# Graph layer on one core: the turn of the keys moved from two steps to four behind their last product

## The chip, the cores and the metric

One core of a Trainium2 chip runs the whole layer in one launch. The metric is the device time of one execution in microseconds (us). TensorE is PE in the rows, its weight load PEld, VectorE is DVE, ScalarE is ACT, GpSimd is POOL, and SyncE's DMA queue is SPq.

## What is computed

The input is a graph of 128 nodes with 768 features each and 4096 edges. A two-layer graph attention network (8 heads, then 1), a linear attention with relu features (12 heads of 64) and a small feed-forward network are added up:

```
xn = layernorm(x)
x  = x + gat(gat(xn, W1, 8 heads), W2, 1 head) + linear_attention(xn, qkv_w, proj_w, proj_mat)
x  = x + gelu(layernorm(x) @ in_weight.T + in_bias) @ out_weight
```

The part that the change touches is in the linear attention: `q` and `k` are the products of `xn` with two 768x768 blocks of `qkv_w` plus a bias; each must be transposed ("turned") before the features `relu(q proj_mat.T)` and `relu(k proj_mat.T)` are taken per head.

## The kernel before, in words

All big products have the 128 nodes as rows. A weight block of 768x768 is one **group** of 6 **steps**; a step is one slab of 128x768 weights (384 KB). `ORDER` (line 36) lists the 20 groups: h0 q k h1 v h2 and so on, so that steps 0 to 5 are head 0, 6 to 11 the queries, 12 to 17 the keys, 18 to 23 head 1, 24 to 29 the values. There are 120 steps.

A step is prepared by four engines in a row. SyncE loads the slab into one of 12 `raw` buffers (line 286; a load waits until the buffer's old slab is done). ScalarE casts it to a rounded `w_hi` (`split_hi`, line 352), VectorE subtracts to get the rest `w_lo` (`split_lo`, line 542), both in rings of 7. TensorE then does three passes in two halves each, six matmuls (line 765): `w_hi` by `xT_hi`, `w_lo` by `xT_hi`, `w_hi` by `xT_lo`. Nine steps (`WHOLE`, line 58: 0 to 4, 28, 41, 46, 63) are done with the unsplit slab and need no cast and no subtraction.

Every engine runs its own loop `for i in range(len(STEPS))`, and tables of numbers say behind which step each small stage stands. The engines do not run in lockstep: ScalarE casts step i+6 in its iteration i (`LEAD_HI`), VectorE subtracts step i+5 (`LEAD_LO`), and TensorE multiplies step i. What holds them together are semaphores.

The keys pass through these places:

- ScalarE, iteration 17: `qk<-acc` (line 451), the copy of the product out of PSUM into `qk`, when step 17 is done.
- TensorE, iteration 19: `turn(qk)` (line 682), six transposes of 128x128 into the PSUM tile `wk`, when the copy is done.
- ScalarE, iteration 19: two copies of 128x384 of the turned keys from `wk` into `qkT` (line 456; the rows name it `scratch`, the tile that it is a part of).
- GpSimd: one memset of `qk` (line 342) behind the turn, for a use in iteration 100.

The queries pass through the same places 6 steps earlier. Around them, for head 0: `scores(0)` on VectorE (line 573, two dot products) in iteration 18; `source_rows(0)` on TensorE (line 793) in iteration 22; on ScalarE `add_scores(0)` (line 382) in iteration 22, `exponent(0)` (line 387) in 24; on VectorE `maximum(0)` (line 587) in 21 and `normalise(0)` (lines 593 and 595) in 22; `turn_att(0)` on TensorE (line 797) in 27. ScalarE's cast of iteration 22 falls out, as step 28 is whole; that of iteration 23 is of step 29.

```
for n, g in enumerate((G_Q, G_K)):
    if i == LAST[g] + QK_TURN:
        pe.wait_ge(qkv_ready, n + 1)
        take_wk(qkT_ready, n + 1)
        turn(qk).then_inc(qkT_psum, 1)
```

Of the kernel before, what the change touches and what calls it, by code (L numbers as in the profile page):

```python
# [44 lines left out]
LAST = [sum(n for _, _, n in GROUPS[:g + 1]) - 1 for g in range(len(GROUPS))]  # L45
# [30 lines left out]
def stages_at(i):  # L76

    return [(name, c) for c, g in CHAINS
            for name, k in (HEAD_AT if c < QKV_AFTER else BESIDE_AT if c < HEADS else TAIL_AT).items()
            if i == LAST[g] + k]  # L80

QK_TAKE, QK_TURN, QK_TURNED, V_TAKE = 0, 2, 2, 3
PAIR_STARTS = (32, 45, 51, 57, 64, 70)
PAIR_AT = dict(zip("pair_features clip features pair_products keep_att pair_num divide".split(), (0, 0, 0, 3, 3, 5, 5)))
CLIPPED = (3, 5)
# [14 lines left out]
def pairs_at(i):  # L102

    return [(name, t) for t, first in enumerate(PAIR_STARTS) for name, k in PAIR_AT.items() if i == first + k]


def build_gps_layer(nc, x, src, dst, w1, w2, qkv, proj, vectors, b1, rows, pm, w_in, b_in, w_out, out):
    ctx = ExitStack()
    with ctx:
# [87 lines left out]
        def blocks(bank):  # L197

            return bank[:, :, 0:HALF]
# [4 lines left out]
        def halves(tile):  # L204
            return tile.rearrange("p (a c) -> p a c", a=2)
# [140 lines left out]
        def _(act):  # L346
            def split_hi(s):
                n = SPLITS_BY[s] - 1
                wait_raw(act, s)
                if n >= PARTS:  # L350
                    act.wait_ge(step_done, NTH_SPLIT[n - PARTS] + 1)
                nc.scalar.copy(w_hi[:, n % PARTS, :], raw_of(s)).then_inc(hi_done, 1)  # L352
# [83 lines left out]
            for i in range(len(STEPS)):  # L436
                if i == ROW_SPLIT_AT:
                    act.wait_ge(rows_landed, 32)
                    nc.scalar.copy(row_parts[:, :], row_sb[:, :]).then_inc(row_hi_ready, 1)
                for name, c in stages_at(i):  # L440
                    if name in stages:
                        stages[name](c)
                for name, t in pairs_at(i):
                    if name in pair_stages:
                        pair_stages[name](t)
                for n, g in enumerate((G_Q, G_K)):
                    if i == LAST[g] + QK_TAKE:
                        act.wait_ge(step_done, LAST[g] + 1)
                        if n:
                            act.wait_ge(qkT_psum, 1)  # L450
                        nc.scalar.copy(halves(qk[:, :]), blocks(acc[BANK[g]])).then_inc(qkv_ready, 1)
                    if i == LAST[g] + QK_TURNED:
                        act.wait_ge(qkT_psum, n + 1)
                        act.wait_ge(count_psum, 1)
                        for a in range(2):
                            last = nc.scalar.copy(qkT[:, 3 * a:3 * a + 3, n, :],
                                                  wk[:, a, 0:HALF].rearrange("p (t n) -> p t n", t=3))
                        last.then_inc(qkT_ready, 1)
                if i == LAST[G_V] + V_TAKE:
                    act.wait_ge(step_done, LAST[G_V] + 1)  # L460
                    for a in range(2):
                        last = nc.scalar.copy(v1[:, a * 6:a * 6 + 6, 0:MD],
                                              acc[BANK[G_V]][:, a, 0:HALF].rearrange("p (h d) -> p h d", d=MD))
                    last.then_inc(qkv_ready, 1)
                if i == AO_HI:
                    act.wait_ge(aoT_psum, 1)
                    nc.scalar.copy(halves(ao_hi[:, :]), blocks(wk)).then_inc(aoT_hi_done, 1)
                if i + LEAD_HI < len(STEPS) and SPLIT[i + LEAD_HI]:
                    split_hi(i + LEAD_HI)
# [209 lines left out]
        def _(pe):  # L679
            def turn(tile):  # L680
                for t in range(TB):
                    last = nc.tensor.transpose(block(wk, t), tile[:, t * P:(t + 1) * P], ident[:, :])  # L682
                return last
# [9 lines left out]
            def turn_x(k):  # L693
                t0, t1 = PIECES[k]
                pe.wait_ge(xn_ready, k + 1)
                for t in range(t0, t1):
                    to = small[:, 0:P] if k == 0 else wk[:, k - 1, (t - t0) * P:(t - t0 + 1) * P]
                    last = nc.tensor.transpose(to, xn[:, t * P:(t + 1) * P], ident[:, :])
                last.then_inc(xT_psum, 1)
# [72 lines left out]
            def count_edges():  # L772
                pe.wait_ge(hot_ready, 2 * EC // HOT_RUN)
                for c in range(EC):
                    u, k = c // HOT_PAIR, c % HOT_PAIR
                    last = nc.tensor.matmul(small[:, 0:P], hot[:, 1, u, :, k], hot[:, 0, u, :, k],
                                            start=(c == 0), stop=(c == EC - 1))
                last.then_inc(count_psum, 1)
# [3 lines left out]
            def take_wk(sem, value):  # L782

                pe.wait_ge(*wk_left[0])
                wk_left[0] = (sem, value)
# [59 lines left out]
            for i in range(len(STEPS)):  # L845
                if i < len(STEPS) - SWAPPED:
                    step(i)
                if i == 0:
                    turn_x(2)
                if i == COUNT_AT:  # L850
                    pe.wait_ge(w_sum_ready, 1)
                    nc.tensor.matmul(plane[:, 0:HID], ones[:, :], w_sum[:, :], start=True, stop=True).then_inc(sums_psum, 1)
                    count_edges()
                for n, g in enumerate((G_Q, G_K)):
                    if i == LAST[g] + QK_TURN:
                        pe.wait_ge(qkv_ready, n + 1)
                        take_wk(qkT_ready, n + 1)
                        turn(qk).then_inc(qkT_psum, 1)
                for name, c in stages_at(i):
                    if name in stages and (name, c) != ("turn_att", HEADS):  # L860
                        stages[name](c)
                for name, t in pairs_at(i):
                    if name in pair_stages:
                        pair_stages[name](t)
                if i == AO_TURN:
                    pe.wait_ge(ao_ready, TB)
                    take_wk(aoT_lo_done, 1)
                    turn(ao).then_inc(aoT_psum, 1)
# [76 lines left out]
```

## Time and profile before

| what | value |
|---|---|
| median of 3 runs | 182.14 us (182.04 to 182.19) |
| the profiled execution, its time | 181.65 us |
| its span, first to last instruction | 179.9 us |
| PE busy | 173.9 us, 97% |
| DVE busy | 159.3 us, 89% |
| ACT busy | 143.2 us, 80% |
| POOL busy | 6.9 us, 4% |
| DMA | 55.75 MB, mean 310 GB/s |
| granted TensorE clock, mean | 1.000 |

The profiled execution is 1.75 us longer than its span, for what lies around it, and 0.49 us shorter than the median. In a row of a timeline the numbers are start and duration in us; `x3` is three instructions of a kind in a run; brackets give how long the engine had been idle before and what ended that. An engine's next instruction can start a little before the last one's end.

### The profile page before, as it was taken

How to read it: one execution, taken by the hardware profiler on the slowest of the kernel's cores; microseconds unless marked ns; L12 is line 12 of the kernel's file. 1: busy time of each engine (PE TensorE's matmuls, PEld its weight loads, DVE VectorE, ACT ScalarE, POOL GpSimd, SP SyncE). 2: the span in 40 equal slices, each digit the busy share in tenths (PEclk: the TensorE clock that was granted, in tenths of full speed). 3: DMA queues.
4: the chain of work that ended last, by engine and by line, in shares of the span. 5: the costliest groups of instructions: out<-in, count | busy, mean ns of one | idle time of the engine just before them, and what ended most of it. 6: DMA issues, size and time to landing. Idle time of an engine off the chain costs nothing.

```text
span 179.9 us, 3056 instructions
## 1 busy us (share of the span) xinstructions
PE 173.9 (97%) x1055; PEld 160.5 (89%) x1055; DVE 159.3 (89%) x266; ACT 143.2 (80%) x252; POOL 6.9 (4%) x18
## 2 busy tenths in 40 slices
PE   7999999899999999999999999999999999999992
PEld 7769999798989987989989799999999999999760
DVE  3899996998999989999996999999999899999361
ACT  3149958987999986798988989987999999784631
POOL 7500000100000000000000000000000000000010
PEclk9999999999999999999999999999999999999999
DMA  5999999999999999989997399999999999920002
GB/s 148 326 400 402 405 368 385 402 408 397 402 406 404 342 342 380 359 297 287 409 399 308 78 347 384 318 261 390 342 284 292 342 391 409 396 97 0 0 0 87
DMA packets 20178, 55.75 MB, mean 310 GB/s; under 512 B 2778, under 2 KB 3642, under 8 KB 20164
## 3 DMA queue, kind: packets, MB, share of 16 engines
q1 hardware_dynamic: 19588, 55.02, 83.4%
q10 hardware_dynamic: 576, 0.56, 1.0%
q8 instruction: 8, 0.13, 0.3%
q14 instruction: 6, 0.05, 0.1%
HBM read 55.17 MB, written 0.39 MB: 309 GB/s over the span
## 4 chain that ended last, share of the span: by engine, by line
PE 78%; DMA 11%; DVE 3%; SPq 3%; ACT 2%; issue 1%; ACTq 0%
PE acc L765 59%; DMA raw<-in_w_dram 7%; PE wk L805 6%; DMA raw<-in_qkv_dram 4%; PE wk L815 4%; PE small L829 3%; SPq L286 2%; PE small L838 1%; DVE w_lo L542 1%; ACT w_hi L352 1%; PE wk L682 1%; PE small L891 1%; PE plane L797 1%; DVE hf L666 1%; PE plane L793 1%
## 5 line engine op out<-in xcount | busy, mean ns | idle before, releaser
L542 DVE TENSOR_TENSOR w_lo<-raw,w_hi 128x768 fp32r<-128x768 f32 x111 | 100.7, 951 | 4.8 <-ACT w_hi L352 4.6
L352 ACT CAST w_hi<-raw 128x768 fp32r<-128x768 f32 x111 | 90.7, 850 | 8.8 <-DMA raw<-in_qkv_dram 3.2
L765 PE MATMUL acc<-w_hi,xT_hi 128*128 128x384 f32 x114 | 32.0, 362 | 0.0
L765 PE MATMUL acc<-w_hi,xT_lo 128*128 128x384 f32 x114 | 29.2, 336 | 0.0
L765 PE MATMUL acc<-w_lo,xT_hi 128*128 128x384 f32 x114 | 29.1, 336 | 0.0
L765 PE MATMUL acc<-w_hi,hid_hi 128*128 128x384 f32 x96 | 25.7, 348 | 0.0
L765 PE MATMUL acc<-w_hi,hid_lo 128*128 128x384 f32 x96 | 24.4, 335 | 0.0
L765 PE MATMUL acc<-w_lo,hid_hi 128*128 128x384 f32 x96 | 24.4, 335 | 0.0
L765 PEld LDWEIGHTS acc<-w_hi,xT_hi 128*128 128x128 f32 x114 | 19.4, 189 | 2.3 <-issue 0.7
L765 PEld LDWEIGHTS acc<-w_hi,xT_lo 128*128 128x128 f32 x114 | 20.6, 188 | 0.0
L765 PEld LDWEIGHTS acc<-w_lo,xT_hi 128*128 128x128 f32 x114 | 20.6, 188 | 0.0
L573 DVE CUSTOM_DVE_ANT_0 dump<-h,vecs 128x768 f32<-128x768 f32 x18 | 17.2, 957 | 2.0 <-ACT h L375 1.2
L765 PEld LDWEIGHTS acc<-w_hi,hid_lo 128*128 128x128 f32 x96 | 17.3, 188 | 0.0
L765 PEld LDWEIGHTS acc<-w_lo,hid_hi 128*128 128x128 f32 x96 | 17.3, 188 | 0.0
L765 PEld LDWEIGHTS acc<-w_hi,hid_hi 128*128 128x128 f32 x96 | 16.5, 189 | 0.8 <-issue 0.7
L406 ACT ACTIVATE yt<-wk,b_sb 128x128 f32<-128x128 f32 x48 | 13.3, 386 | 0.4 <-PE wk L805 0.4
L765 PE MATMUL acc<-raw,xT 128*128 128x384 f32 x36 | 12.8, 493 | 0.1
L805 PE MATMUL wk<-attT,h 128*128 128x128 f32 x96 | 12.0, 275 | 0.0
L805 PEld LDWEIGHTS wk<-attT,h 128*128 128x128 f32 x96 | 11.8, 191 | 0.0
L765 PEld LDWEIGHTS acc<-raw,xT 128*128 128x128 f32 x36 | 6.4, 190 | 3.9 <-ACT xT L363 0.4
L375 ACT COPY h<-acc 128x768 f32<-128x768 f32 x9 | 7.2, 802 | 1.2 <-PE acc L765 1.2
L414 ACT ACTIVATE et<-yt,columns 128x768 f32<-128x768 f32 x8 | 7.9, 990 | 0.0
(122 smaller groups left out, 187.3 us busy)
## 6 DMA issues: line engine op xcount, KB each, us to landing
raw<-in_w_dram SPq DMA_DIRECT2D x96, 384.0 KB, 6.3
raw<-in_qkv_dram SPq DMA_DIRECT2D x18, 384.0 KB, 9.9
vecs<-in_vectors_dram SPq DMA_DIRECT2D x9, 768.0 KB, 6.4
raw<-in_proj_dram SPq DMA_DIRECT2D x6, 384.0 KB, 5.1
x_sb<-in_x_dram SPq DMA_DIRECT2D x1, 192.0 KB, 2.9
x_sb<-in_x_dram ACTq DMA_DIRECT2D x1, 192.0 KB, 3.2
out_dram<-yt ACTq DMA_DIRECT2D x1, 192.0 KB, 2.1
out_dram<-yt SPq DMA_DIRECT2D x1, 192.0 KB, 2.3
```

The source lines that it names most:

```text
L286: sp.dma_start(raw[:, u % RAW, :, :], weight_view(u)).then_inc(raw_landed[u % RAW], 16)
L352: nc.scalar.copy(w_hi[:, n % PARTS, :], raw_of(s)).then_inc(hi_done, 1)
L375: nc.scalar.copy(halves(h[:, c % 2, :]), blocks(acc[BANK[g]])).then_inc(h_ready, 1)
L406: last = nc.scalar.activation(yt[:, t * P:(t + 1) * P], block(wk, t), ACT.Identity, bias=b1_sb[:, c, t:t + 1], scale=1.0)
L414: nc.scalar.activation(et[:, :], yt[:, :], ACT.Exp, bias=minus_one[:, 0:1], scale=1.0).then_inc(elu_exp_ready, 1)
L542: nc.vector.tensor_tensor(w_lo[:, n % PARTS, :], raw_of(s), w_hi[:, n % PARTS, :].bitcast(F32), ALU.subtract).then_inc(lo_done, 1)
L573: return nc.vector.tensor_tensor_reduce(out=dump[:, :], in0=h[:, c % 2, :], in1=vecs[:, a, :], scale=1.0, scalar=0.0, op0=ALU.mult, op1=AL ...
L666: nc.vector.tensor_tensor(hf[:, c0:c1], acc[BANK[G_OUT]][:, a, 0:c1 - c0], x_sb[:, c0:c1], ALU.add).then_inc(res_ready, 1)
L765: last = nc.tensor.matmul(bank[:, a, 0:c1 - c0], left, right[:, c0:c1], start=opens and k == 0, stop=closes and k == len(passes) - 1)
L805: last = nc.tensor.matmul(block(wk, t), h[:, c % 2, cols], attT[:, :], start=True, stop=True)
L815: last = nc.tensor.matmul(wk[:, h, m * MF:(m + 1) * MF], pm_sb[rows_, m * P:(m + 1) * P], qkT[rows_, t, :, :].rearrange("p a n -> p (a n)" ...
L829: last = nc.tensor.matmul(small[:, h * P:(h + 1) * P], feats[:, h, k_at:k_at + P], feats[:, h, q_at:q_at + P], start=(m == 0), stop=(m == 1))
```

## The change

The table entries for taking, turning and taking the turned tile get one number for the queries and one for the keys. The queries' stay at 0, 2, 2. The keys' become 0, 4, 4: TensorE turns them in iteration 21 in place of 19, and ScalarE takes the turned tile in iteration 21 in place of 19.

```
-QK_TAKE, QK_TURN, QK_TURNED, V_TAKE = 0, 2, 2, 3
+QK_TAKE, QK_TURN, QK_TURNED, V_TAKE = (0, 0), (2, 4), (2, 4), 3
...
-                    if i == LAST[g] + QK_TAKE:
+                    if i == LAST[g] + QK_TAKE[n]:
...
-                    if i == LAST[g] + QK_TURNED:
+                    if i == LAST[g] + QK_TURNED[n]:
...
-                    if i == LAST[g] + QK_TURN:
+                    if i == LAST[g] + QK_TURN[n]:
```

On TensorE, inside head 1's group, the rows from the last pass of step 18 on; `xT_hi` and `xT_lo` stand still, `w_hi` and `w_lo` move, and L682 is the turn:

```order
 L765 MATMUL acc<-w_hi,xT_lo 128x384 x2
+L765 MATMUL acc<-w_hi,xT_hi 128x384 x2
+L765 MATMUL acc<-w_lo,xT_hi 128x384 x2
+L765 MATMUL acc<-w_hi,xT_lo 128x384 x2
+L765 MATMUL acc<-w_hi,xT_hi 128x384 x2
+L765 MATMUL acc<-w_lo,xT_hi 128x384 x2
+L765 MATMUL acc<-w_hi,xT_lo 128x384 x2
 L682 MATMUL wk<-ident,qk 128x128 x6
-L765 MATMUL acc<-w_hi,xT_hi 128x384 x2
-L765 MATMUL acc<-w_lo,xT_hi 128x384 x2
-L765 MATMUL acc<-w_hi,xT_lo 128x384 x2
```

The turn moves behind the twelve matmuls of steps 20 and 21, and stands directly ahead of step 22.

On ScalarE, from the casts of steps 19 to 22 on; L451 takes the keys' product, L456 takes the turned keys, L382 is `add_scores(0)`:

```order
 L352 CAST w_hi<-raw 128x768 x4
 L451 COPY qk<-acc 128x768
-L352 CAST w_hi<-raw 128x768 x2
+L352 CAST w_hi<-raw 128x768 x4
 L456 COPY scratch<-wk 128x3x128 x2
-L352 CAST w_hi<-raw 128x768 x3
+L352 CAST w_hi<-raw 128x768
 L382 ACTIVATE expo<-plane,alpha 128x128
```

The two copies move behind the casts of steps 25 and 26; the cast of step 27 stays between them and `add_scores(0)`. The order on VectorE, GpSimd and SyncE does not change.

## Rows read from the trace of the kernel before

**Rows 1.** The page: what the DMA queues moved in 40 slices of 4.5 us

```profile
GB/s 148 326 400 402 405 368 385 402 408 397 402 406 404 342 342 380 359 297 287 409 399 308 78 347 384 318 261 390 342 284 292 342 391 409 396 97 0 0 0 87
```

**Rows 2.** The chain that ended last, pieces of 20.8 to 163.6 us: start, us, what

```profile
20.81 11.75 DMA raw<-in_w_dram
...
33.31 0.80 ACT qk L451
...
34.16 0.88 PE wk L682 x6
...
38.16 0.11 PE plane L793
...
139.67 23.93 PE acc L765 x138
```

**Rows 3.** Timeline of PE around the turn of the queries, then of the keys

```profile
26.05 0.82 PE L682 MATMUL wk<-ident,qk 128*128 128x128 f32 x6
...
27.77 0.33 PE L765 MATMUL acc<-w_hi,xT_hi 128*128 128x384 f32 x1
...
32.97 0.51 PE L765 MATMUL acc<-w_hi,xT_lo 128*128 128x384 f32 x2
34.16 0.88 PE L682 MATMUL wk<-ident,qk 128*128 128x128 f32 x6 [0.68 <-ACT qk L451]
...
35.92 0.33 PE L765 MATMUL acc<-w_hi,xT_hi 128*128 128x384 f32 x1
```

**Rows 4.** Timeline of PE: the starts of steps 23, 27 and 105

```profile
38.03 0.42 PE L765 MATMUL acc<-w_hi,xT_hi 128*128 128x384 f32 x1
...
42.30 0.33 PE L765 MATMUL acc<-w_hi,xT_hi 128*128 128x384 f32 x1
...
154.07 0.33 PE L765 MATMUL acc<-w_hi,hid_hi 128*128 128x384 f32 x1
```

**Rows 5.** Timeline of ACT: the casts of steps 17 and 22, then on to exponent(0)

```profile
27.03 0.84 ACT L352 CAST w_hi<-raw 128x768 fp32r<-128x768 f32 x1 [1.68 <-DMA raw<-in_qkv_dram]
...
32.58 0.83 ACT L352 CAST w_hi<-raw 128x768 fp32r<-128x768 f32 x1
...
35.47 0.86 ACT L456 COPY scratch<-wk 128x384 f32<-128x384 f32 x2
36.22 2.31 ACT L352 CAST w_hi<-raw 128x768 fp32r<-128x768 f32 x3
38.43 0.38 ACT L382 ACTIVATE expo<-plane,alpha 128x128 f32<-128x128 f32 x1
39.41 0.84 ACT L352 CAST w_hi<-raw 128x768 fp32r<-128x768 f32 x1 [0.60 <-DMA raw<-in_qkv_dram]
40.15 0.40 ACT L387 ACTIVATE expo<-score,columns 128x128 f32<-128x128 f32 x1
```

**Rows 6.** Timeline of DVE: w_lo of 22, scores(0), 23, maximum(0), normalise(0), 27, 105

```profile
33.64 0.95 DVE L542 TENSOR_TENSOR w_lo<-raw,w_hi 128x768 fp32r<-128x768 f32 x1
...
35.50 0.96 DVE L573 CUSTOM_DVE_ANT_0 dump<-h,vecs 128x768 f32<-128x768 f32 x1
...
36.39 0.95 DVE L542 TENSOR_TENSOR w_lo<-raw,w_hi 128x768 fp32r<-128x768 f32 x1
...
39.00 0.28 DVE L587 CUSTOM_DVE_ANT_0 score<-expo,absent 128x128 f32<-128x128 f32 x1
...
40.58 0.29 DVE L593 CUSTOM_DVE_ANT_0 score<-expo,count 128x128 f32<-128x128 f32 x1 [0.42 <-ACT expo L387]
...
40.99 0.94 DVE L542 TENSOR_TENSOR w_lo<-raw,w_hi 128x768 fp32r<-128x768 f32 x1
...
151.83 0.95 DVE L542 TENSOR_TENSOR w_lo<-raw,w_hi 128x768 fp32r<-128x768 f32 x1
```

**Rows 7.** Timeline of POOL: the memset behind the turn

```profile
35.10 0.74 POOL L342 MEMSET qk<- 128x768 f32 x1 [27.25 <-PE wk L682]
```

**Rows 8.** Waits of PEld from 34 us on: total us, times, longest

```profile
PEld plane L797 <- ACT att L391: 0.7, 2, 0.4
```

## The prediction

> **What bounds the kernel now.** I read four views in this order. The slices come first: the loads run at about 400 GB/s for most of the first 58 us and mostly lower later [rows 1], while TensorE, by the table above, is busy for 97% of the span. So an early stage in which the loads set the pace is followed by one in which TensorE does. The chain of waits dates the border: up to 32.6 us it is a DMA of a weight slab, then ScalarE's copy of the keys' product, then the turn on TensorE at 34.16, and behind that nothing but TensorE's own work, up to the 23.93 us that end at 163.6 [rows 2]. The last thing that held TensorE is thus the wait that this change moves. Of the waits of TensorE's weight loads from 34 us on, beside this one and one in the tail, the largest real one is 0.7 us in two pieces, for the attention weights [rows 8]. So what is gained ahead of about 45 us should come out at the end, unless a shorter wait appears first. The timelines tell that.
>
> **What the turn costs now.** Steady steps start 1.04 us apart. The last pass of step 19 starts at 32.97 and takes 0.35 to issue, so the turn could have started at 33.32; it starts at 34.16 [rows 3]: 0.84 us lost. The queries' turn had no wait: from its start at 26.05 to the start of the second step behind it at 27.77 are 1.72 us; the keys' takes 34.16 to 35.92, 1.76 [rows 3]. The 0.04 more is what getting going again costs. Removed: 0.84 + 0.04 = **0.88 us**. The turn itself (1.72 - 1.04 = 0.68 us) stays on TensorE in full and is only put elsewhere.
>
> **Where TensorE stands then.** Step 20 would start at 33.32, step 21 at 34.36 (its w_lo was done ahead of 33.64, when VectorE began the next one [rows 6]). The turn starts at 35.40; its `qk` is ready at 33.31 + 0.80 = 34.11 [rows 2], so no wait. Step 22 is then done issuing at 35.40 + 1.72 = 37.12; its w_lo ends at 33.64 + 0.95 = 34.59 [rows 6]. The row of scores follows (0.11 on the chain [rows 2]), whose source was ready by 35.50, where VectorE went on to its second dot product [rows 6]. Step 23 could start at about 37.16, against 38.03 [rows 4].
>
> **What is late next.** VectorE has no idle time there, and the change doesn't touch its order: w_lo of step 23 runs from 36.39 to 37.34, those of 24 and 25 follow, and maximum(0) begins at their end, 39.00 [rows 6]. Step 23 starts at about 37.39, not 37.16: 0.23 is given back. Steps 24 to 26 follow at 38.5, 39.6 and 40.6; their w_lo come at about 38.2, 39.0 and, directly behind maximum(0), 39.00 + 0.28 + 0.95 = 40.2, in time. Step 27 would start at 41.66, but its w_lo runs from 40.99 to 41.93 [rows 6]; before, TensorE took it at 42.30 [rows 4]. So step 27 can move by 42.30 - 41.93 = 0.37 at most.
>
> Why is that w_lo so late? It stands behind normalise(0) (40.58), which waited 0.42 for exponent(0) (40.15), which stands behind the cast of step 29, which waited 0.60 for its slab until 39.41 [rows 5, 6]. This is the early stage's pace again. Slab 22 was cast at 32.58 on landing (the chain ends its DMA there [rows 2]), slab 29 at 39.41: 6.83 us for 7 slabs, 0.976 each. Nothing that TensorE gains brings slab 29 earlier. The gain that passes this gate is between 0 (if TensorE can't follow a w_lo closer than the 0.37 us that the row shows) and 0.33 (if it follows as fast as the turn followed the copy: 34.16 against 34.11, 0.05). The nearest row is the second, another wait of TensorE for a finished operand, so 0.37 - 0.05 = 0.32, less the 0.04 for getting going: **0.28 us**, call it 0.27.
>
> A rule that speaks against even this: the Trainium skill (SBUF — State Buffer, Summary: rules for kernel authors) has about 358 GB/s for transfers from HBM to SBUF. By it, as an estimate, a slab of 384 KB takes 1.10 us and seven of them 7.7, slab 29 would come 0.86 later, and the gain would be 0. The trace disagrees here (0.976 us per slab, 402 to 408 GB/s in the slices of 36 to 54 us [rows 1]), and the trace decides.
>
> **ScalarE.** The two copies (0.86 us together) move behind the casts of steps 25 and 26. Nothing is added, but the casts they change places with need landed slabs. By the pace above slab 25 lands at 32.58 + 3 x 0.976 = 35.51 and slab 26 at 36.48. ScalarE is free at 35.47: cast 25 starts at 35.53, cast 26 at 36.50 (0.24 later than ScalarE was free for it), ends 37.33. The turned keys have been there since about 36.3 (the memset that waits for the turn began 0.94 behind the turn's start [rows 3, 7]; 35.40 + 0.94), so no wait. Copies to 38.1, cast 27 to 38.8, add_scores(0) from 38.72, not 38.43 [rows 5]. That is 0.29 late, and costs nothing as long as cast 29 waits for its slab: the idle 0.60 becomes 0.31. maximum(0) slips from 39.00 to about 39.14, w_lo of step 26 at about 40.3, against a need at 40.6, and exponent(0), at 40.15, has its input by 39.5.
>
> **The others.** GpSimd's memset moves from 35.10 to about 36.34 and is wanted 115 us later. It ran beside a dot product of VectorE at 35.50, which with 0.96 us took no longer than a w_lo of the same size without it, 0.95 [rows 6, 7]; now it runs beside w_lo of step 23. Taken at nothing; the other end is its whole length, 0.74. SyncE's queue: no DMA moves, and its loads wait for w_lo and finished steps that stay or come up to 0.3 earlier. Nothing is queued behind TensorE's new wait but its own work.
>
> **Sum.** 0.88 removed, 0.23 given back at step 23, the rest down to 0.27 at step 27. Behind it TensorE's steps have w_lo to spare: the least that I found is at step 105, whose w_lo ends at 152.78 for a start at 154.07, 1.29 us [rows 4, 6]. The work of ScalarE and VectorE hangs on TensorE's there, so 0.27 goes through to the end: 181.65 - 0.27 = 181.38 for the profiled execution. The median of the runs shown is 0.49 above that execution; from it, 182.14 - 0.27 = **181.87**. A measurement of this kernel can tell about 0.2%, 0.36 us, from no change; the forecast is inside that.
>
> **The rivals.**
>
> *Nothing at all.* If slab 29 lands 0.33 us or more later than in this trace, step 27 waits for it before and after alike. The profiled execution is quicker than the runs by 0.49, so some of them may be so. The same comes of the memset holding w_lo of step 23: 0.65 late (36.39 to 37.04), that would end at 38.0, steps 23 to 27 would start where they do now. Time 182.14. For it: the margin is thin. Against: the 0.976 us per slab is very even.
>
> *The whole gain.* If slab 29 lands 0.3 us or more earlier, cast 29 is behind ScalarE's own work, normalise(0) comes at 40.2, w_lo of step 27 ends near 41.5, and TensorE is bound only by w_lo of step 23: 38.03 - 37.39 = 0.64. Time 181.50. For it: it needs only a small shift. Against: the loads run without a pause at over 400 GB/s [rows 1] and have nothing to give.
>
> *Slower: the copies no longer fill ScalarE's wait for slab 26.* Before, ScalarE does 0.86 us of copies while slabs 25 and 26 land; after, it comes to them with nothing else to do. If slab 26 lands J late, everything behind slips by J on top of the 0.29; in the kernel before its cast has 0.48 to spare (36.22 + 0.74 = 36.96 [rows 5] against 36.48). From J = 0.4 on exponent(0) and w_lo of step 27 slip, and from 1.1 on the difference to the kernel before is full, 0.49 + 0.29 = 0.78; less the 0.32 that step 27 has, the kernel is 0.46 slower: 182.60. For it: slabs can come late; ScalarE waited 1.68 us for that of step 17 [rows 5]. Against: ahead of that one the queue held the vectors' 768 KB and small tables, and nothing such stands ahead of slab 26.
>
> **How the numbers follow.** Forecast 0.60 (gains of 0.05 to 0.36), nothing at all 0.17, the whole gain 0.13, slower by ScalarE 0.10. Faster by over 0.2%: 0.13 and 0.05 for the forecast's upper edge, 0.18. Slower: 0.10 and 0.02 for changes by chance, 0.12. Same: 0.70. The range goes from the whole gain, 181.45 with the measurement's scatter, to 182.35: no gain with scatter and half of the slower case.
>
> **What would show it.** Right: no idle time ahead of L682 at about 35.4; a wait of a fifth of a us or less for w_lo ahead of step 23; step 27 close behind its w_lo, 0.2 to 0.35 earlier than 42.30; cast 29 still on its slab's landing, with about 0.3 idle in place of 0.60; add_scores(0) near 38.7. Wrong: cast 29 without a wait, or w_lo of step 27 away from 41.0; a w_lo of step 23 longer than 0.96; an idle time on ScalarE ahead of cast 26 well above 0.24; or, with all this in place, a later wait of TensorE that takes the 0.27 back.

## The result, and the profile after

Five executions of each kernel on one chip: the changed kernel 180.80 us in the median (180.68 to 181.53), the kernel before 182.14 (181.43 to 182.24), ratio 0.9952, 95% interval 0.9932 to 0.9971. That is 0.9 us by the ratio and 1.3 by the medians, against a forecast of 0.27 us; the range, 181.45 to 182.35, began above the median measured. The profiled execution took 180.68 us (before 181.65): 0.97 less.

PE around the turn and at the starts of steps 23, 27 and 30 in the changed kernel (start, duration, in us):

```profile
35.31 0.82 PE L682 MATMUL wk<-ident,qk 128*128 128x128 f32 x6
...
37.05 0.42 PE L765 MATMUL acc<-w_hi,xT_hi 128*128 128x384 f32 x1
...
41.33 0.36 PE L765 MATMUL acc<-w_hi,xT_hi 128*128 128x384 f32 x1
...
46.45 0.42 PE L765 MATMUL acc<-w_hi,xT_hi 128*128 128x384 f32 x1
```

The turn starts at 35.31, with no idle time ahead of it (before, 0.68 [rows 3]), and step 23 at 37.05 against 38.03, step 27 at 41.33 against 42.30 [rows 4]. Step 30 starts at 46.45; before, it was 47.41:

```profile
47.41 0.42 PE L765 MATMUL acc<-w_hi,xT_hi 128*128 128x384 f32 x1
```

So TensorE is 0.96 to 0.98 ahead from here to the end, and nothing is given back. The forecast had 0.6 of it given back to VectorE's w_lo. Why it wasn't stands in ACT's timeline of the changed kernel:

```profile
11.78 0.83 ACT L352 CAST w_hi<-raw 128x768 fp32r<-128x768 f32 x1 [1.21 <-DMA raw<-in_w_dram]
...
36.49 0.85 ACT L456 COPY scratch<-wk 128x384 f32<-128x384 f32 x2
37.23 0.85 ACT L352 CAST w_hi<-raw 128x768 fp32r<-128x768 f32 x1
...
38.66 0.83 ACT L352 CAST w_hi<-raw 128x768 fp32r<-128x768 f32 x1 [0.32 <-DMA raw<-in_qkv_dram]
```

and in DVE's (w_lo of steps 23 to 25, then w_lo of step 27):

```profile
35.65 2.69 DVE L542 TENSOR_TENSOR w_lo<-raw,w_hi 128x768 fp32r<-128x768 f32 x3
...
40.25 0.94 DVE L542 TENSOR_TENSOR w_lo<-raw,w_hi 128x768 fp32r<-128x768 f32 x1
```

The cast of step 29 still waits for its slab, 0.32 us where the forecast said 0.31, but at 38.66, not 39.41 [rows 5]: the slab itself came 0.75 earlier. So did the slabs ahead of it (slab 22 was cast at 31.82 against 32.58 [rows 5]) and what hangs on them, w_lo of step 23 (35.65 against 36.39) and of step 27 (40.25 against 40.99 [rows 6]). With that, w_lo of step 27 is done at 41.19, 0.14 ahead of TensorE, which is no longer held by anything. From the start of step 5 to that of step 27 are 41.33 - 16.15 = 25.18 us here and 42.30 - 16.23 = 26.07 before: 0.89 less, the whole of the 0.88 that the prediction had as removed, and none of it came back.

And the slabs were early before the kernels differ at all. The cast of step 5, on landing, is at 11.78 in this trace and at 12.40 in the first of the kernel before. The chain of waits of the changed kernel (start, duration, what; two of its pieces) reaches back to the very first load without another DMA in it:

```profile
0.80 2.96 DMA x_sb<-in_x_dram
...
16.34 7.36 PE acc L765 x42
```

So 0.97 may be two things: what the change does, and slabs that happened to land early. The experiments had to part them. Last, GpSimd's memset of 0.74 us started at 36.19. It ran beside w_lo of step 23 (35.65 to 36.60) and its two followers, and held none: the three took 2.69 us, the same as in the kernel before, where they start at 36.39 [rows 6].

### The profile page after: what moved, and what is told of

The parts are those of the page before. It is cut to its first block, busy times and chain, and to the rows that moved or that the text cites. A ratio compares the mean times of both kernels' runs of the same rounds, so it can differ in the third digit from the quotient of the medians.

```text
span 178.9 us, 3056 instructions
## 1 busy us (share of the span) xinstructions
PE 173.5 (97%) x1055; PEld 160.3 (90%) x1055; DVE 159.4 (89%) x266; ACT 143.3 (80%) x252; POOL 6.8 (4%) x18
## 4 chain that ended last, share of the span: by engine, by line
PE 93%; DVE 3%; DMA 2%; ACT 0%; issue 0%; POOL 0%; DVEq 0%
PE acc L765 72%; PE wk L805 6%; PE wk L815 4%; PE small L829 3%; DMA x_sb<-in_x_dram 2%; PE small L838 1%; PE wk L682 1%; PE small L776 1%; PE acc L733 1%; PE small L891 1%; PE plane L797 1%; DVE hf L666 1%; PE plane L793 1%; PE acc L902 1%; PE acc L877 0%; DVE stats L668 0%
```

## The experiments

Each kernel ran 8 or 12 times, beside 31 or 35 executions of the kernel before on the same chip. Three chips were used, one for each set of four. The theories: **L**, the landings of the slabs up to step 29 set the time, and they differ from one execution to the next; **G**, the change itself is worth about 0.2 to 0.3 us, and its two halves (TensorE's turn and ScalarE's copies) belong together; **C**, the change is worth 0.5%, with the landings brought forward by it.

**The kernel before, once more.** No edit.

> The kernel before, unchanged, run again, to see how much the landing times of the slabs and the time differ from one execution to the next with no edit at all. Theory L (the difference between the two profiled executions is partly one of loads: slab 29 landed 0.74 us earlier in the changed kernel's, from slab 1 on, where nothing was changed yet): the profiled execution here has slab 29's cast at some other time than 39.41, anywhere from 38.6 to 39.9, and step 22 starts as much earlier or later, since the copy of the keys stands behind the cast of slab 22 on its landing; ratio of the times within 0.2% of 1. Theory C (the change itself brings the loads forward): slab 29's cast is again within 0.1 of 39.41.

Median 181.90, ratio 0.9993 (0.9973 to 1.0012). Single executions went from 181.20 to 183.06. The profiled one took 182.10, 0.45 more than the first profile; slab 29 came 0.47 later, and step 30 started 0.47 later. ACT's cast of step 29, then PE's first matmul of step 30:

```profile
39.88 0.84 ACT L352 CAST w_hi<-raw 128x768 fp32r<-128x768 f32 x1 [0.60 <-DMA raw<-in_qkv_dram]
```

```profile
47.88 0.42 PE L765 MATMUL acc<-w_hi,xT_hi 128*128 128x384 f32 x1
```

This is L: the same code has its slabs at other times. It also gives two yardsticks. The slab that the kernel before hangs on is that of step 22: its cast, then the keys' copy, then the turn, and nothing holds TensorE behind that. From the cast of step 22 to the start of step 30 are 47.88 - 33.05 = 14.83 us here and 47.41 - 32.58 = 14.83 in the first profile. Slab 29 comes 6.83 behind slab 22 in both, so the distance from the cast of step 29 to step 30 is 8.00 in both as well, though w_lo of step 27 is done 0.36 ahead of TensorE and holds nothing.

**The changed kernel, once more.** No edit.

> The changed kernel, unchanged, on the same chip as the run beside it. Theory L: the cast of step 29 differs from 38.66 by tenths of a us in either direction, step 27 starts 0.05 to 0.2 behind its w_lo wherever that falls, and against the kernel before on the same chip the gain is 0.2 to 0.4 us (0.1 to 0.2%), less than the 0.5% first measured. Theory C: the gain is again about 0.9 us (0.5%) and the cast of step 29 is again at 38.66.

Median 181.69 against 181.82, ratio 0.9985 (0.9967 to 1.0003). The profiled execution took 181.80, more than the first profile of the kernel *before*. Its slab 29 was late (cast at 39.74), and here the new wait that the prediction described is there, in the timeline of DVE (w_lo of step 27) and of PE (steps 27 and 30):

```profile
41.33 0.94 DVE L542 TENSOR_TENSOR w_lo<-raw,w_hi 128x768 fp32r<-128x768 f32 x1
```

```profile
42.32 0.44 PE L765 MATMUL acc<-w_hi,xT_hi 128*128 128x384 f32 x1 [0.17 <-DVE w_lo L542]
...
47.56 0.42 PE L765 MATMUL acc<-w_hi,xT_hi 128*128 128x384 f32 x1
```

w_lo of step 27 ends at 42.27 and TensorE starts 0.05 behind it. From the cast of step 29 to step 30 are 7.82 us, in the first profile of the change 46.45 - 38.66 = 7.79. But slab 29 came 39.74 - 32.70 = 7.04 us behind slab 22 here, not 6.83, and from the cast of step 22 to step 30 are 14.86 us, 0.03 more than before. In this execution the change gained nothing: the later slab 29 took all of it, as the prediction's first rival has it.

**TensorE's half alone.**

```
-QK_TAKE, QK_TURN, QK_TURNED, V_TAKE = (0, 0), (2, 4), (2, 4), 3
+QK_TAKE, QK_TURN, QK_TURNED, V_TAKE = (0, 0), (2, 4), (2, 2), 3
```

> Only TensorE's half of the change: the keys are turned in iteration 21, but ScalarE still wants them in its iteration 19, ahead of the cast of step 25. Theory G (what is gained is TensorE's lost wait, and ScalarE's copies must move along or its casts are held): ScalarE idles about 0.6 us for the turn at 36.1, the copies end at 37.0, casts 25 to 27 at 39.4, w_lo of step 27 comes 0.3 us later than in the changed kernel; time 0.3 to 0.5 us above the changed kernel. Rival (ScalarE's place does not matter, all of it is covered): the same time as the changed kernel within 0.1 us.

Median 181.76, ratio 0.9995 (0.9980 to 1.0010): nothing is left of a gain, though the medians of this and the changed kernel (181.69) lie too close to tell 0.3 apart. ACT's timeline can:

```profile
36.31 0.86 ACT L456 COPY scratch<-wk 128x384 f32<-128x384 f32 x2 [1.36 <-PE wk L682]
...
39.52 0.84 ACT L352 CAST w_hi<-raw 128x768 fp32r<-128x768 f32 x1
```

ScalarE stands idle for 1.36 us waiting for the turn (I had 0.6, for later slabs), and casts 25 to 27 and add_scores(0) come later for it. The cast of step 29 no longer waits for its slab but for ScalarE. The slabs were about as early as in the first profile of the change (slab 22 cast 0.12 later), yet step 30 started at 47.37, not 46.45. None of its 12 executions was below 181.44; the changed kernel's lowest beside it was 180.97, the kernel before's 181.02. So early slabs are of no use to this half.

**One iteration later in place of two.**

```
-QK_TAKE, QK_TURN, QK_TURNED, V_TAKE = (0, 0), (2, 4), (2, 4), 3
+QK_TAKE, QK_TURN, QK_TURNED, V_TAKE = (0, 0), (2, 3), (2, 3), 3
```

> Turn and taking of the keys one iteration later instead of two (20 in place of 19). Theory G: the turn can start at 34.36, 0.25 behind the copy's end at 34.11, so nearly the whole of TensorE's wait is gone as well; the same time as the changed kernel within 0.1 us. Rival (each further step moved brings more): half of the changed kernel's gain.

Median 181.50, ratio 0.9986 (0.9966 to 1.0006); the turn at 34.54, 0.05 behind the copy's end and about 0.16 later than TensorE could have started it (its last pass ahead of the turn begins at 34.03 and takes 0.35 to issue; before, 0.84 were lost). From the cast of step 29 to step 30 are 47.59 - 39.78 = 7.81 us, from that of step 22 14.64: as good as two iterations, as G has it.

**The small tables out of the way.** In both kernels:

```
-COUNT_AT, COUNTED_AT, SCALED_AT = 4, 10, 17
+COUNT_AT, COUNTED_AT, SCALED_AT = 4, 10, 26
...
-ROWS_AFTER, SMALLS_AFTER, VECS_AFTER, FIRST_VECS_AFTER = 6, 18, 13, 16
+ROWS_AFTER, SMALLS_AFTER, VECS_AFTER, FIRST_VECS_AFTER = 6, 30, 13, 16
```

> The kernel before, with the three small tables (pm twice, b1) loaded behind slab 30 in place of slab 18, and their scaling on VectorE in iteration 26 in place of 17. In the trace of before, the slabs of steps 18 and 19 land 1.22 and 1.40 us behind their neighbours in place of 0.98: 0.66 us of the queue's time lie ahead of slab 29 for nothing. Theory L (the landing times of slabs 22 and 29 set the time of the whole kernel; TensorE's own pace is the floor under it): slabs 19 to 30 land 0.66 earlier, TensorE's wait ahead of the keys' turn falls from 0.84 to 0.2 or nothing, the median falls by 0.5 to 0.8 us against the kernel before. Rival D (the scatter between executions has another source, and the landings only go with it): within 0.2 us of the kernel before.

> The same edit on the changed kernel. Theory L: slab 29 lands 0.66 earlier, step 27 is no longer held by its w_lo, TensorE runs at its own pace from step 5 on, 25.18 us from the start of step 5 to that of step 27; the median is 0.6 to 0.9 below the kernel before, and only 0 to 0.15 us below the other run of this edit: with the slabs early, the wait that the change removes is no longer there. Rival D: 0.27 below the kernel before, as for the change alone.

Kernel before with this edit: 180.92, ratio 0.9957 (0.9937 to 0.9977). Changed kernel with it: 180.91, ratio 0.9947 (0.9927 to 0.9967), and 8 executions of it between 180.67 and 181.37. Both as L said. In the first, TensorE's turn of the keys is not moved, and yet has no wait (timeline of PE, the turn and step 30):

```profile
33.27 0.82 PE L682 MATMUL wk<-ident,qk 128*128 128x128 f32 x6
...
47.33 0.41 PE L765 MATMUL acc<-w_hi,xT_hi 128*128 128x384 f32 x1 [0.48 <-DVE w_lo L542]
```

With the slabs early enough the change has nothing to remove. The second line is a new wait: the vectors of head 1 now stand behind the tables in the queue, VectorE's dot products for them started at 44.34 after 2.14 us idle, and so this execution lost at step 30 what it had won. The profile names nothing that ended these 2.14 us; for the tables speaks that with them behind slab 32 (below) the same dot products started at 43.12. The execution took 181.85, the slowest of its 12. In the second kernel's trace step 5 starts at 16.34 and step 27 at 41.49, 25.15 apart; in the first profile of the change 25.18: TensorE's own pace.

**One load more.** Both kernels get, behind slab 17, a load of 384 KB that nobody uses:

```
+                if u == 17:
+                    sp.dma_start(et[:, :], w1[0:P, 0:D]).then_inc(spare_landed, 16)
```

> The kernel before with one more load of 384 KB put behind slab 17 (its data is not used). Theory L: slabs 18 and on land 0.98 later, step 27 starts 0.98 later and so does everything; the time is 0.9 to 1.0 us longer. Rival D: under 0.3 us longer.

> The same load in the changed kernel. Theory L: slab 29 lands 0.98 later; 0.9 to 1.0 us longer than the changed kernel in executions whose slabs land as in the trace of before, and 0.2 to 0.3 shorter than the other run of this edit, for the part of the wait that the change takes away holds however late the slabs are. Rival S (a late slab 26 costs the changed kernel its cover, as the prediction's slower case has it): 0.2 or more longer than the other run of this edit.

Kernel before with it: 182.75, ratio 1.0042 (1.0020 to 1.0064): above the 31 executions beside it by 1.00 us in the medians, 0.76 by the ratio. Changed kernel with it: 182.35, ratio 1.0027 (1.0005 to 1.0049), 0.4 below the other, and 0.66 above the changed kernel's 181.69 on another chip, less than the 0.9 I had expected but far from nothing. L holds for both. The change's share is there in the two traces with late slabs: 14.83 us from the cast of step 22 to step 30 in the kernel before, 14.66 in the changed one. The runs alone can't show it, as their means differ by 0.25 +- 0.41 us. The slower rival of the prediction needed a late slab 26 alone; with all slabs late its price did not appear. The wait for w_lo of step 23, which the forecast had, is in this trace of the changed kernel, 0.06 behind the end of that w_lo at 38.45 (the added lines shift the numbers: L769 is the product, L546 w_lo):

```profile
38.51 0.45 PE L769 MATMUL acc<-w_hi,xT_hi 128*128 128x384 f32 x1 [0.63 <-DVE w_lo L546]
```

**The changed kernel, a third time.** No edit.

> The changed kernel a third time, for the size of its effect over more executions. Theory G (the change is worth what it takes off the path from slab 29's landing to step 30, 8.03 us before and 7.81 to 7.84 in two executions of the change, so 0.2 us; the rest of the first difference was earlier slabs): 0.1 to 0.4 us below the kernel before on the same chip, ratio 0.998 to 0.9995; in the trace step 30 starts 7.8 us behind slab 29's landing, or later than that only if TensorE's own pace from step 5 on holds it. Rival C (the change is worth 0.5%, and the run on the other chip was the odd one): ratio 0.993 to 0.997.

Median 181.56 against 181.81, ratio 0.9984 (0.9962 to 1.0006); 46.80 - 39.02 = 7.78 us, and 46.80 - 32.12 = 14.68 from the cast of step 22.

**The wait removed in another way.** In the kernel before, ScalarE takes the keys one iteration earlier, and the turn stays:

```
-QK_TAKE, QK_TURN, QK_TURNED, V_TAKE = (0, 0), (2, 4), (2, 4), 3
+QK_TAKE, QK_TURN, QK_TURNED, V_TAKE = (0, -1), (2, 2), (2, 2), 3
```

> The turn stays where it is in the kernel before (iteration 19), but ScalarE copies the keys' product one iteration earlier, ahead of the cast of step 22 instead of behind it. Theory G (TensorE's wait at the turn came of the copy standing behind a cast that waited for its slab): the copy starts about 0.9 us earlier, TensorE's wait ahead of the turn is gone or under 0.1, w_lo of step 22 comes 0.3 later, step 27 is held by its own w_lo as in the changed kernel, step 30 starts 7.8 to 7.9 us behind slab 29's landing; the same 0.2 us as the change. Rival S (it is the place of the turn that matters): no gain, 8.03.

The median, 181.73, says nothing (ratio 0.9995, 0.9969 to 1.0020: its executions scattered from 181.03 to 183.20). The trace shows that TensorE's wait is gone: the copy ran at 32.54 and the turn at 33.50 without a wait. It does not show a gain. On ACT (casts 22 and 29) and on PE (step 27):

```profile
33.23 0.83 ACT L352 CAST w_hi<-raw 128x768 fp32r<-128x768 f32 x1
...
40.43 0.83 ACT L352 CAST w_hi<-raw 128x768 fp32r<-128x768 f32 x1 [1.63 <-DMA raw<-in_qkv_dram]
```

```profile
43.01 0.45 PE L765 MATMUL acc<-w_hi,xT_hi 128*128 128x384 f32 x1 [0.65 <-DVE w_lo L542]
```

Step 30 started at 48.23, 7.80 us behind the cast of step 29, as with the change. But this slab 29 was far behind the others (ScalarE stood idle for 1.63 us ahead of it), and step 27 waited for its w_lo until 42.97. The kernel before would have waited for it too: its step 27 starts 42.30 - 32.58 = 9.72 behind the cast of step 22, here at 42.95 at the latest, ahead of 42.97. So this trace is the rival "nothing at all", and whether the earlier copy alone is worth 0.2 us is not shown.

**The small tables behind slab 32.** As above with 32 and 27 for 30 and 26.

> As the first run with late small tables on the kernel before, but behind slab 32 and so behind the vectors of head 1, scaled on VectorE in iteration 27. Theory L: slabs 19 to 29 land as early as there, and the vectors of head 1 no longer stand behind the tables, so w_lo of step 30 is early as well: 0.7 to 1.0 below the kernel before, few executions above 181.3. Rival: the tables now hold something else (the scaling ahead of w_lo of step 32), no better than the first placing.

> The same edit on the changed kernel. Theory L: TensorE's own pace is the floor from step 5 on, 180.7 to 181.0 us; 0 to 0.15 us below the other run of this edit, and the fastest kernel of the study.

Kernel before with this edit: 181.06, ratio 0.9961 (0.9939 to 0.9983). Changed kernel with it: 181.31, ratio 0.9970 (0.9948 to 0.9992). The gain of early slabs is there again, but not more of it, and the changed kernel was not the faster of the two (the means differ by 0.14 +- 0.27 us). In its trace 0.13 us are lost by step 33 and 0.28 at step 36 beside the first trace of the change; I did not follow these up.

The two traces are of use all the same, since by chance both slabs landed alike. Kernel before with this edit, then changed kernel with it, the cast of step 22 and the start of step 30:

```profile
31.90 0.84 ACT L352 CAST w_hi<-raw 128x768 fp32r<-128x768 f32 x1
...
46.74 0.42 PE L765 MATMUL acc<-w_hi,xT_hi 128*128 128x384 f32 x1
```

```profile
31.90 0.83 ACT L352 CAST w_hi<-raw 128x768 fp32r<-128x768 f32 x1
...
46.57 0.42 PE L765 MATMUL acc<-w_hi,xT_hi 128*128 128x384 f32 x1
```

Slab 29 was cast at 38.74 and 38.75. At equal landings the change is worth 0.17 us. The pair also settles whether the edit helped by moving VectorE's scaling of the tables (0.18 and 0.28 us) away from the turn: the kernel before with it needs 14.84 us from the cast of step 22 to step 30, as without it, so the gain is the landing.

Eleven traces in one table (the time of each profiled execution; the other columns from its timeline; "left" is time less start of step 30):

| kernel | time | cast 22 | cast 29 | step 30 | cast 22 to step 30 | cast 29 to step 30 | left |
|---|---|---|---|---|---|---|---|
| before | 181.65 | 32.58 | 39.41 | 47.41 | 14.83 | 8.00 | 134.24 |
| before, again | 182.10 | 33.05 | 39.88 | 47.88 | 14.83 | 8.00 | 134.22 |
| before, one load more | 182.64 | 33.59 | 40.42 | 48.42 | 14.83 | 8.00 | 134.22 |
| before, tables behind slab 32 | 181.12 | 31.90 | 38.74 | 46.74 | 14.84 | 8.00 | 134.38 |
| changed | 180.68 | 31.82 | 38.66 | 46.45 | 14.63 | 7.79 | 134.23 |
| changed, again | 181.80 | 32.70 | 39.74 | 47.56 | 14.86 | 7.82 | 134.24 |
| changed, third time | 181.04 | 32.12 | 39.02 | 46.80 | 14.68 | 7.78 | 134.24 |
| changed, one load more | 182.56 | 33.70 | 40.54 | 48.36 | 14.66 | 7.82 | 134.20 |
| changed, tables behind slab 32 | 181.19 | 31.90 | 38.75 | 46.57 | 14.67 | 7.82 | 134.62 |
| one iteration later | 181.78 | 32.95 | 39.78 | 47.59 | 14.64 | 7.81 | 134.19 |
| keys taken early | 182.44 | 33.23 | 40.43 | 48.23 | 15.00 | 7.80 | 134.21 |

In the last row the cast of step 22 stands behind the copy of the keys, not at its slab's landing. Left out are the half-change, whose cast of step 29 waits for ScalarE, and the two with the tables behind slab 30.

The table holds two chains. The kernel before starts step 30 14.83 us behind the cast of step 22. The changed kernel starts it 7.8 us behind the cast of step 29, or as soon as TensorE's own pace lets it, which in the first and third traces came to the same. How much the change gains thus depends on how far slab 29 comes behind slab 22: with the usual 6.83 to 6.90 us it is 0.15 to 0.20, with the 7.04 of the second trace nothing.

## Why the prediction was wrong, point by point

**What failed is the claim that slab 29 lands where the trace of before has it.** The sum took one execution's landings (39.41) as the kernel's, and only the three runs' scatter of 0.15 us was on the table when it took 0.36 us for what a measurement can tell; so the range ended at 181.45. By the sum, 0.23 of the 0.88 us is given back at step 23 and 0.38 more by step 27. In the first trace of the change both terms measured 0, since the slabs and with them the w_lo of steps 23 and 27 were 0.74 us earlier. The same kernel's executions go from 181.02 to 183.07, and over the eight traces with the loads unchanged the cast of step 29 goes from 38.66 to 40.43. The start was off as well: 182.14 is the median of the first five executions of the kernel before, while those beside the later runs have 181.75 to 181.82.

The rival "the whole gain" came nearest, with slabs 0.3 us or more earlier and a price of 181.50, though its sign, a cast of step 29 that no longer waits, is not in the trace (0.32 idle); it got 0.13 with the argument that the loads "have nothing to give". They needn't give anything: they land at another time in another execution. It also capped the gain by w_lo of step 23, left at 37.34, though an early slab moves that too.

**The size of the change itself came out a little smaller than forecast.** Forecast 0.27; with both slabs landing alike the pair of traces gives 0.17, and the rest of the table 0.15 to 0.20, or nothing where slab 29 came later behind slab 22. The executions of the two further runs, 24 of the change against 82 of the kernel before, differ in their means by 0.22 +- 0.18 us (0.12%; the second number is 1.96 standard errors). The term that was too small is that of getting going after the wait: 0.04 in the sum, but between steps 27 and 30 are 5.11 us before [rows 4, and step 30 at 47.41] and 5.24 in the second trace of the change, 0.13 more.

**Where the first 0.97 us went, then.** The cast of step 22, on which the kernel before hangs, was 0.76 earlier, and 14.83 - 14.63 = 0.20 is the change. This holds for the profiled pair, as far as the kernel before keeps its 14.83 with slabs so early; with the tables moved it kept it (14.84 at 31.90). That the other four executions of the changed kernel were early in the same way is argued from the time alone; they left no timeline. Their difference, 1.06 +- 0.42 us between the means of five and five, lies outside what the later runs give, so five executions on that chip were either lucky in a row or the chip had early slabs for one kernel and not for the other. This stays open. Theory C, a change that is itself worth 0.5%, is not borne out: the two further runs have 0.9985 and 0.9984, and neither interval reaches down to 0.9952. What makes the landings differ was not found; slab 5 is already cast at 11.78 in one trace of the change and 12.73 in another, long before the change is reached, so it is not the change.

**The steps.** No idle ahead of the turn: right, 35.31 for 35.4. Step 23 a fifth of a us late: not in the first trace, whose slabs were early; in the second it started at 37.72, 0.25 behind its w_lo, unheld as well; held at last in the trace with one load more. Step 27 close behind its w_lo: there at 0.05 in the second trace, and the gate as forecast. Cast 29's idle 0.31: measured 0.32, in the further traces of the change 0.50 and 0.36. The copies' move: right, and the half-change shows that they must move. GpSimd's memset at nothing: right. From the cast of step 22 to that of step 29 are 6.83 us in both traces of the kernel before. The Trainium skill (SBUF — State Buffer, Summary: rules for kernel authors) has about 358 GB/s, by which, as an estimate, slab 29 would come 0.86 later. The traces disagree with it here again. Two readings of the prediction were off without touching its sum: the slices of 36 to 54 us read 397 to 408 GB/s, not 402 to 408 [rows 1], and the small tables stand behind slab 18 in the queue, so that ahead of slab 17 there were only the vectors. No slower case was met.

## What to carry to other kernels

Where a chain of waits passes through a load in the first part of the span, one execution's landing time is a draw, not a constant. Measure the change at an equal landing: from the load that the chain of waits passes through to a point behind it. Take the right load for each kernel. Here that was slab 22 before the change (14.83 or 14.84 us in four traces) and slab 29 after it (7.78 to 7.82 in five), where the times scattered by 2 us; and when the two kernels hang on different loads, compare only traces in which both landed alike. Before moving the work that waits for a late load, look what stands ahead of that load in its queue: moving 152 KB of small tables out of the way brought about 0.8 us, and the reordering about 0.2.

## What I had not expected

The scatter itself: executions of the unchanged kernel before from 181.02 to 183.07 us, with what is left behind step 30 the same to 0.05 us (134.19 to 134.24) in the nine traces of the table with the tables in their old place. And small tables are dear in the queue: three loads of 152 KB together held the next slabs up by about 0.66 us, two thirds of the 0.98 us that a 384 KB slab takes; taking them away lowered the median by 0.8 us, about what they had cost.
